# Gated attention and token mixing in one block of the program, with row norms and shifted inputs of the mixing made elsewhere

## The chip, the core and the metric

The kernel runs on one core of a Trainium2 chip. Time is the device time of one execution in microseconds, the median of three. The core has five engines with a queue of instructions each: TensorE (PE; its weight loads are listed as PEld), VectorE (DVE), ScalarE (ACT), GpSimd (POOL) and SyncE (SP), which here only issues transfers. They meet through semaphores: an instruction waits until a counter has reached a value, and counts another up when it is done.

## The reference, cut to what matters

The model is two layers over 8 batches of 512 tokens with 256 channels, each of attention and a feed-forward part: gated attention, token mixing, Hedgehog attention, mixture of experts. Every part is applied to the normalised rows of x, and its output is normalised and added to x. The change concerns the first two. `_ln` and `_layernorm` take away a row's mean and divide by its standard deviation.

```python
# gated attention (first part), its end
out = gate * (qo + lo)
out = out @ Wo.T + bo
return _ln(out, ln2_w, ln2_b)

# token mixing (second part), on the normalised rows of x
x_prev = jnp.concatenate([jnp.zeros((B, 1, C), x.dtype), x[:, :-1, :]], axis=1)
xr = mu_r * x + (1.0 - mu_r) * x_prev
xk = mu_k * x + (1.0 - mu_k) * x_prev
r = jax.nn.sigmoid(jnp.einsum('btc,dc->btd', xr, W_r))
k = jnp.einsum('btc,dc->btd', xk, W_k)
k_act = jnp.square(jax.nn.relu(k))
out = r * jnp.einsum('btc,dc->btd', k_act, W_v)
```

## The kernel before, in words

x stays in on-chip memory for the whole kernel: 128 partitions, and for each of the 8 batches four tiles of 128 tokens by 256 channels. Each part of a layer is a block of the program of its own. A block ends when all engines have come to its end, and none starts the next one before. The order on each engine is the order in which the code is written; the loops over the batches run on the chip, with the first and the last batch written out apart. There is no scheduler.

A row norm has three steps. `Norm.stats` on VectorE takes bn_stats of the four tiles and turns them into mean and variance with seven small instructions. `Norm.root` on GpSimd (L140) takes the variance to the power -0.5; where ScalarE applies the norm, `root_shift` also multiplies by the mean (L146). Then either `Norm.apply` on VectorE (L169) or `Norm.scaled` on ScalarE (L150) writes the normalised tile, four instructions a batch. `s.z` is the one buffer for the normalised input of a batch.

Gated attention (`gau_layer`): in each batch VectorE makes the z of the next one (`front_stats`, `front_norm`), TensorE transposes it (L527), and the norms of a batch's output (`rest_stats`, `rest_norm`, `rest_affine`, `rest_add`) lie in the next batch. For the last batch they stand behind the loop, with nothing else in the queues but the statistics and z of mixing's batch 0 (`ahead_stats`, `ahead_norm`). Then a barrier clears the semaphores.

Mixing (`mix_layer`), for batch b:

- TensorE: K product of xkT (L801), R product of xrT (L807), transposes of z(b+1) into banks 0 and 1 (L793), KV product (L818).
- ScalarE: norm of y(b-1) into zn (L150), Relu of K (L706), Sigmoid of R (L711), copy of the transposed z(b+1) into zT (L699), one column to the right, with a zero ahead.
- GpSimd: root for z(b+1), square of Relu(K) into kaT (L685), root and shift for y(b).
- VectorE: statistics of x(b+1), z(b+1) (L169), x += zn of batch b-1 (L764), shift: dT = difference of zT and zT one column on (L745), xkT and xrT = mu * dT + zT (L749); gate: y = KV * r (L757), statistics of y(b).
- SyncE: issues the weight loads of Hedgehog (`HedgehogLoads.issue`), 24 transfers, once at the block's start.

Of the kernel before, what the change touches and what calls it, by code (L numbers as in the profile page):

```python
# [22 lines left out]
P = 128  # L23
# [75 lines left out]
class Norm:  # L99
# [62 lines left out]
    def ahead_norm(self, nc, s, steps):  # L162
        steps.eng.wait_ge(s.ahead_rstd, s.aheads)
        for t in range(TT):
            steps.did(self.apply(nc, s.z[:, t * D:(t + 1) * D], tile_of(s.x, 0, t), t))
        steps.settle()

# [5 lines left out]
def gau_layer(nc, s, w):  # L173

    x, nm, bank, ident = s.x, s.norm, s.bank, s.ident
    with ExitStack() as ctx:
        sb = lambda n, shape, d=F32: ctx.enter_context(nc.sbuf_tensor("gau_" + n, shape, d))
        sems = []

        def sem(n):  # L180
            sems.append(ctx.enter_context(nc.semaphore("gau_" + n)))
            return sems[-1]

        wqk = Split(sb, "wqk", [P, KC, 2 * QK])
        wv = Split(sb, "wv", [P, KC, H])
        wg = Split(sb, "wg", [P, KC, H])
        wo = Split(sb, "wo", [P, EC, D])
        cos, sin = sb("cos", [P, T]), sb("sin", [P, T])
        turn = sb("turn", [P, P])
        ln1 = sb("ln1", [P, 2, KC])  # L190
        bqk = sb("bqk", [P, 1])
        gamma, beta = sb("gamma", [P, 2]), sb("beta", [P, 2])
        bg = sb("bg", [P, EC])
        bv_row = sb("bv_row", [P, H])
        bo_row = sb("bo_row", [P, D])
        ln2 = sb("ln2", [P, 2, D])
# [12 lines left out]
        k_tok = sb("k_tok", [P, TT, P])
        sim = sb("sim", [P, TT, GROUP])  # L210
        att = sb("att", [P, TT, P])
        kv = sb("kv", [P, H])
        lq = sb("lq", [QK, T])
        gT = sb("gT", [P, EC, T])
        oT = Split(sb, "oT", [P, EC, T])
        y = sb("y", [P, TT, D])
        zn = sb("zn", [P, TT, D])
        wz = sb("wz", [P, TT, D])
        rel_dram = nc.dram_tensor("rel_dram", (2 * GROUP,), F32, kind="Internal").ap()

        w_early, w_vec, w_rows, w_small = sem("w_early"), sem("w_vec"), sem("w_rows"), sem("w_small")
        w_late = [sem(f"w_late_{n}") for n in ("v", "g", "o")]
        pos_in, rel_out, rel_in = sem("pos_in"), sem("rel_out"), sem("rel_in")
        x_first, x_rest = sem("x_first"), sem("x_rest")
        fill = sem("fill")
        dve_step = s.steps.sem
        var_ready, rstd_ready = sem("var_ready"), sem("rstd_ready")
        z_ready, zT_done = sem("z_ready"), sem("zT_done")
        w_high, w_low, xn_high, xn_low, o_high, o_low = (sem(n) for n in (
# [8 lines left out]
        y_moved, zn_ready, wz_ready = sem("y_moved"), sem("zn_ready"), sem("wz_ready")  # L238

        b_out = [bank[3], bank[4], bank[2], bank[7]]  # L240
        block = ctx.enter_context(nc.Block())

        @block.sync
        def _(sp):
# [22 lines left out]
        def _(pool):  # L267
# [1825 lines left out]
```

## Time and profile before

| | us |
|---|---|
| median of 3 runs | 1274.29 (1272.7 to 1274.62) |
| profiled execution | 1273.8 |
| its span | 1272.0 |
| TensorE busy in it | 1001.6 (79%) |
| VectorE | 863.9 (68%) |
| ScalarE | 495.8 (39%) |
| GpSimd | 477.9 (38%) |
| mean granted TensorE clock | 0.897 |

The span is the time from the first to the last instruction; the profiled execution's own time is 1.8 us more. The stages follow each other: gated attention up to 310, mixing from 311 to 450, Hedgehog attention from 450, then the mixture of experts. Busy shares of the whole say little about one of them, so it is read by stretches. A granted clock of 1.00 is 2.4 GHz, of 0.50 is 1.2 GHz.

### The profile page before, as it was taken

What the parts mean: (1) busy time and instruction counts of PE and PEld (TensorE: products, weight loads), DVE (VectorE), ACT (ScalarE), POOL (GpSimd) and SP (SyncE); (2) the same over time, 40 slices, a digit from 0 to 9 for tenths busy, and PEclk for the clock granted to TensorE, in tenths of its full rate; (3) what the DMA queues carried; (4) which work ended last, traced back from release to release, by engine and by line L of the source; (5) the groups of instructions that cost most, each with busy time, mean ns of one, the idle gap of its engine ahead of it and who ended that gap; (6) DMA issues with size and microseconds to landing.
All of it is one profiled execution on the core that took longest, in us unless ns stands there. A gap on an engine that the chain in (4) does not pass through costs nothing. (4 is left out here: it accounts for less than half of the span.)

```text
span 1272.0 us, 23472 instructions
## 1 busy us (share of the span) xinstructions
PE 1001.6 (79%) x8739; PEld 805.0 (63%) x8739; DVE 863.9 (68%) x2131; ACT 495.8 (39%) x893; POOL 477.9 (38%) x389
## 2 busy tenths in 40 slices
PE   5999999993877659898889988480189999999920
PEld 4666666662655547776677766480078888888820
DVE  5788888877788757786688765647656655665317
ACT  4333333330233235555555554230044444444314
POOL 1221122221222235455455542300227666665343
PEclk9999999996998979999999999555589999999965
DMA  7000000001000000000000000540115455543256
GB/s 253 1 1 0 0 0 0 0 1 41 1 0 0 0 1 2 3 2 1 0 0 0 0 1 2 187 140 1 60 59 112 110 110 106 104 105 61 31 100 197
DMA packets 51726, 56.97 MB, mean 45 GB/s; under 512 B 11348, under 2 KB 43605, under 8 KB 51669
## 3 DMA queue, kind: packets, MB, share of 16 engines
q1 hardware_dynamic: 37794, 37.97, 9.2%
q0 software_dynamic: 12288, 17.05, 8.2%
q10 hardware_dynamic: 1586, 1.19, 0.3%
q8 instruction: 37, 0.61, 0.2%
q14 instruction: 21, 0.16, 0.0%
HBM read 35.09 MB, written 21.10 MB: 44 GB/s over the span
## 5 line engine op out<-in xcount | busy, mean ns | idle before, releaser
L140 POOL TENSOR_TENSOR ln_rstd<-ln_var,ln_mhalf 128x4 f32<-128x4 f32 x72 | 78.2, 1086 | 375.7 <-DVE ln_var L134 375.7
L1525 POOL DMA_INDIRECT acc_dram<-moe_o,moe_mine x64 | 107.4, 1679 | 113.1 <-ACT moe_o L1571 96.1
L1777 DVE TENSOR_TENSOR moe_h<-bank,moe_gate 128x512 f32<-128x512 f32 x64 | 44.2, 691 | 100.7 <-PE bank L87 100.7
L946 POOL TENSOR_TENSOR hh_feat<-hh_ex,hh_rtot 128x1024 f32<-128x1024 f32 x32 | 62.0, 1936 | 122.1 <-DVE hh_rtot L1135 122.1
L1516 POOL DMA_INDIRECT moe_got<-z_dram,moe_mine x64 | 70.9, 1107 | 96.6 <-DVE moe_mine L1742 77.4
L85 PE MATMUL bank<-moe_rh,moe_wl 128*128 128x512 f32 x256 | 102.6, 401 | 1.5 <-issue 1.5
L86 PE MATMUL bank<-moe_rl,moe_wh 128*128 128x512 f32 x256 | 100.9, 394 | 0.0
L87 PE MATMUL bank<-moe_rh,moe_wh 128*128 128x512 f32 x256 | 100.8, 394 | 0.0
L85 PE MATMUL bank<-moe_wh,moe_hl 128*128 128x256 f32 x256 | 73.0, 285 | 0.0
L86 PE MATMUL bank<-moe_wl,moe_hh 128*128 128x256 f32 x256 | 72.5, 283 | 0.0
L87 PE MATMUL bank<-moe_wh,moe_hh 128*128 128x256 f32 x256 | 72.5, 283 | 0.0
L1581 ACT ACTIVATE moe_gate<-bank 128x512 f32<-128x512 f32 x64 | 38.3, 599 | 85.7 <-PE bank L87 85.7
L85 PEld LDWEIGHTS bank<-moe_rh,moe_wl 128*128 128x128 f32 x256 | 48.8, 191 | 11.8 <-issue 1.8
L1235 PE MATMUL bank<-ident,hh_feat 128*128 128x128 f32 x256 | 38.2, 298 | 22.6 <-ACT hh_yT L1004 17.1
L87 PEld LDWEIGHTS bank<-moe_rh,moe_wh 128*128 128x128 f32 x256 | 48.7, 190 | 10.5
L86 PEld LDWEIGHTS bank<-moe_rl,moe_wh 128*128 128x128 f32 x256 | 48.9, 191 | 9.5
L121 DVE BATCH_NORM_STATS2 ln_stats<-x 128x6 f32 (+1 forms) x128 | 44.8, 413 | 12.7 <-PEq L875 6.3
L86 PEld LDWEIGHTS bank<-moe_wl,moe_hh 128*128 128x128 f32 x256 | 49.1, 192 | 0.3
L85 PEld LDWEIGHTS bank<-moe_wh,moe_hl 128*128 128x128 f32 x256 | 49.1, 192 | 0.3
L87 PEld LDWEIGHTS bank<-moe_wh,moe_hh 128*128 128x128 f32 x256 | 49.1, 192 | 0.0
L1049 ACT ACTIVATE hh_att<-bank 128x512 f32<-128x512 f32 x64 | 34.7, 595 | 36.4 <-PE bank L1246 36.4
L937 POOL TENSOR_TENSOR hh_ex<-hh_p,hh_pmax 128x512 f32<-128x512 f32 x32 | 33.9, 1059 | 38.6 <-DVE hh_pmax L1127 36.5
(275 smaller groups left out, 2982.7 us busy)
## 6 DMA issues: line engine op xcount, KB each, us to landing
moe_raw<-in_w SPq DMA_DIRECT2D x24, 512.0 KB, 5.0
x<-in_x SPq DMA_DIRECT2D x8, 512.0 KB, 11.6
z_dram<-moe_o SPq DMA_DIRECT2D x8, 512.0 KB, 4.4
acc_dram<-moe_zeros SPq DMA_DIRECT2D x8, 512.0 KB, 5.0
cl_y<-acc_dram SPq DMA_DIRECT2D x8, 512.0 KB, 4.7
out<-cl_y SPq DMA_DIRECT2D x8, 512.0 KB, 3.2
moe_got<-z_dram,moe_mine POOLq DMA_INDIRECT x64, 2.8
acc_dram<-moe_o,moe_mine POOLq DMA_INDIRECT x64, 3.8
```

What stands on the lines that cost most here:

```text
L85: nc.tensor.matmul(out, sl, mh, start=first, stop=False)
L86: nc.tensor.matmul(out, sh, ml, start=False, stop=False)
L87: return nc.tensor.matmul(out, sh, mh, start=False, stop=last)
L121: steps.did(nc.vector.bn_stats(self.st[:, t, :], tiles[t]))
L140: pool.tensor_tensor(self.rstd[:, :], self.var[:, :], self.mhalf[:, :], ALU.pow).then_inc(rstd_ready, 1)
L946: pool.tensor_tensor(feat[:, par, :].rearrange("p (h e) -> p h e", e=HD), ex[:, :, :, :].rearrange("p h s e -> p (h s) e"), rtot[:, :, :]. ...
L1049: nc.scalar.activation(att[:, r, :, :], b_sc[r][:, :].rearrange("p (c i) -> p c i", c=FC), ACT.Relu).then_inc(odd_ready, 1)
L1235: mm = nc.tensor.transpose((b_fq, b_fk)[i][:, c * P:(c + 1) * P], feat[:, par, f:f + P], ident[:, :])
L1516: pool.indirect_dma_start(got[:, e % 2, j, :], None, s.z_dram, rows_of(e, j))\
L1525: pool.indirect_dma_start(s.acc_dram, rows_of(e, j), o[:, j, :], None, compute_op=ALU.add)\
L1581: nc.scalar.activation(gate[:, q % 2, :], bank[2 + q % 2][:, :], ACT.Silu).then_inc(gate_ready, 1)
L1777: nc.vector.tensor_tensor(h[:, q % 2, :], bank[4 + q % 2][:, :], gate[:, q % 2, :], ALU.mult)\
```

## The change

Both parts now stand in one block (`front`). `gau_layer` and `mix_layer` no longer open blocks; they build functions for each engine, and the attention's functions call those of mixing at their end. The buffers of mixing lie over those of attention, so mixing's first ones share their place with attention's early ones (past with lin and lcos, for one). The semaphores are cleared once, behind mixing.

- The last attention batch makes the z of mixing's batch 0 where the others make the next z, TensorE transposes it there, and ScalarE and VectorE make its shifted inputs ahead of the attention's last output.
- The attention's last norms are written between the first steps of mixing on VectorE and GpSimd.
- zT and dT are gone. ScalarE writes `past` = (1 - mu) * (transposed z, one column to the right) straight from the bank, for each of mu_k and mu_r (L724 of the new kernel), and VectorE makes xkT and xrT = mu * bank + past (L786). Banks 0 and 1 are read by both, one after the other.
- z of batches 1 to 7 is applied by ScalarE (`norm_z`) with the statistics taken two batches ahead; a third `Norm` is added.
- TensorE transposes z(b+1) between the K and R products, not between R and KV.
- GpSimd takes the root of y(b-1) between the two squares of batch b.
- Hedgehog's loads are issued by SyncE behind mixing's, in the attention's first batch. Their maps are cleared by GpSimd there too.

```diff
--- before.py
+++ after.py
+        body(B - 1, last=True)
+        s.mix.open_pool(pool)
+        root(3 * B - 1)
+        s.mix.square(pool, 0)
+        scale_ln2(B - 1)
+        root(3 * B)
+        s.mix.gpsimd(pool)
...
-            rest_stats(B - 1)
-            s.norm2.ahead_stats(nc, s, steps)
-            rest_norm(3 * B - 1)
-            s.norm2.ahead_norm(nc, s, steps)
-            rest_affine(B - 1)
-            rest_add(B - 1, 3 * B)
+        rest_stats(B - 1)
+        rest_norm(3 * B - 1)
+        s.mix.vector(dve, steps, lambda: rest_affine(B - 1), lambda: rest_add(B - 1, 3 * B))
...
+    def move_past(act, b):
+
+        for k in range(KC):
+            act.wait_ge(zT_done, KC * b + k + 1)
+            for j in range(2):
+                nc.scalar.activation(past[:, j, k, 1:T], bank[k][:, 0:T - 1], ACT.Identity,
+                                     scale=rest_mu[:, 1 - j, k:k + 1]).then_inc(past_ready, 1)
+
+    def norm_z(act, b):
+        act.wait_ge(shift_ready, b)
+        act.wait_ge(zT_done, KC * b)
+        for t in range(TT):
+            nz.scaled(nc, z[:, t * D:(t + 1) * D], tile_of(x, b, t), t).then_inc(z_ready, 1)
...
+    def shift(dve, j, b):
+
+        dst, ready = ((xkT, xk_ready), (xrT, xr_ready))[j]
+        for k in range(KC):
+            dve.wait_ge(past_ready, 2 * KC * b + 2 * k + 2)
+            nc.vector.scalar_tensor_tensor(out=dst[:, k, :], in0=bank[k][:, :], scalar=mu[:, 1 - j, k:k + 1],
+                                           in1=past[:, j, k, :], op0=ALU.mult, op1=ALU.add).then_inc(ready, 1)
...
+    def vector(dve, steps, affine, add):
+
+        shift(dve, 0, 1)
+        stats_z(steps, 2)
+        affine()
+        dve.wait_ge(r_done, HALVES)
+        shift(dve, 1, 1)
+        gate(dve, 0, first=True)
+        add()
+        stats_y(dve, steps, 0)
```

The loop of GpSimd, with the root of y between the squares:

```diff
+        def body(b, last=False):
+            pool.wait_ge(k_ready, KC * b + 1)
+            pool.tensor_tensor(kaT[:, 0, :], kT[:, 0, :], kT[:, 0, :], ALU.mult).then_inc(ka_ready, 1)
+            root_y(pool, b - 1)
+            pool.wait_ge(k_ready, KC * b + 2)
+            pool.tensor_tensor(kaT[:, 1, :], kT[:, 1, :], kT[:, 1, :], ALU.mult).then_inc(ka_ready, 1)
+            if not last:
+                root_z(pool, b + 2)
```

In what order the instructions stand, at three places. First TensorE, in one turn of the mixing loop, before:

```order
L826 ISA
L801 MATMUL bank<-mix_xkT,mix_wk 128x512 x4
L807 MATMUL bank<-mix_wr,mix_xrT 128x256 x8
L790 ISA
L793 MATMUL bank<-ident,z 128x128 x8
L818 MATMUL bank<-mix_wv,mix_kaT 128x256 x8
```

and now:

```order
L896 ISA
L868 REGISTER_ALU
L871 MATMUL bank<-mix_xkT,mix_wk 128x512 x4
L856 ISA
L859 MATMUL bank<-ident,z 128x128 x8
L882 MATMUL bank<-mix_wr,mix_xrT 128x256 x8
L890 MATMUL bank<-mix_wv,mix_kaT 128x256 x8
```

The instructions are the same; the transposes moved ahead of the R product.

Rows that read ISA or REGISTER_ALU set up addresses and semaphore values for the turn. Second VectorE, in one turn of the mixing loop, from the end of the statistics of x to the shifted inputs, before:

```order
L134 TENSOR_SCALAR ln_var<-ln_v 128x4
L169 TENSOR_SCALAR z<-x,ln_mean,ln_rstd 128x256 x4
L763 ISA
L764 ISA
L764 TENSOR_TENSOR x<-x,mix_zn 128x1024
L744 ISA
L745 TENSOR_TENSOR mix_dT<-mix_zT 128x512
L744 REGISTER_ALU
L745 TENSOR_TENSOR mix_dT<-mix_zT 128x512
L57 REGISTER_ALU
L749 SCALAR_TENSOR_TENSOR mix_xkT<-mix_dT,mix_mu,mix_zT 128x512 x2
L749 SCALAR_TENSOR_TENSOR mix_xrT<-mix_dT,mix_mu,mix_zT 128x512 x2
```

and now, from the start of the turn (the statistics' middle rows are left out):

```order
L786 SCALAR_TENSOR_TENSOR mix_xkT<-bank,mix_mu,mix_past 128x512
L785 REGISTER_ALU
L786 SCALAR_TENSOR_TENSOR mix_xkT<-bank,mix_mu,mix_past 128x512
L121 ISA
...
L134 TENSOR_SCALAR ln_var<-ln_v 128x4
L840 ISA
L786 SCALAR_TENSOR_TENSOR mix_xrT<-bank,mix_mu,mix_past 128x512 x2
L804 ISA
L805 ISA
L805 TENSOR_TENSOR x<-x,mix_zn 128x1024
```

z and the two dT are gone, the two multiply-adds for xkT stand ahead of the statistics of x and those for xrT behind, and both read a bank.

Third ScalarE, from the attention's last copies to mixing's first Sigmoid, before:

```order
L353 ACTIVATE gau_oT_high<-gau_oT 128x512 x4
L176 UNCONDITIONAL_BRANCH
L694 UNCONDITIONAL_BRANCH
L721 ACT_TABLE_LOAD
L699 ACTIVATE mix_zT<-bank 128x512 x2
L706 ACTIVATE mix_kT<-bank 128x512 x2
L711 ACTIVATE mix_r<-bank 128x512 x2
```

and now:

```order
L351 ACT_TABLE_LOAD
L354 ACTIVATE gau_oT_high<-gau_oT 128x512 x4
L724 ACTIVATE mix_past<-bank,mix_rest_mu 128x511 x4
L150 ACTIVATE z<-x,ln_shift,ln_rstd 128x256 x4
L750 ACTIVATE mix_kT<-bank 128x512 x2
L724 ACTIVATE mix_past<-bank,mix_rest_mu 128x511 x4
L760 ACTIVATE mix_r<-bank 128x512 x2
```

The table load moved ahead of the attention's last copies, two copies became four scaled ones, and norms of z were added.

## Rows read from the trace of the kernel before

**Rows 1.** Stretches: us, busy of PE, PEld, DVE, ACT, POOL, clock, DMA.
```profile
226.00:260.00 34.00, 31.52 (x181) 23.36 (x180) 28.67 (x69) 12.89 (x21) 8.22 (x6) 1.00 0.00 0
293.00:311.00 18.00, 0.00 (x0) 0.02 (x1) 15.31 (x47) 0.02 (x1) 5.62 (x5) 0.59 0.00 0
399.00:415.00 16.00, 12.37 (x46) 9.17 (x45) 13.60 (x34) 5.20 (x10) 4.30 (x5) 0.89 0.00 0
```

**Rows 2.** Waits in mixing, 334 to 432: us, times, longest.
```profile
PE bank L793 <- DVE z L169: 22.0, 6, 4.3
...
DVE z L169 <- POOL ln_rstd L140: 6.7, 6, 1.1
```

**Rows 3.** Groups in mixing, 334 to 432: busy us, mean ns, idle before.
```profile
L169 DVE TENSOR_SCALAR z<-x,ln_mean,ln_rstd 128x256 f32 x24 | 17.1, 773 | 6.7 <-POOL ln_rstd L140 6.7
...
L685 POOL TENSOR_TENSOR mix_kaT<-mix_kT 128x512 f32<-128x512 f32 x12 | 12.7, 1080 | 1.7 <-ACT mix_kT L706 1.7
L150 ACT ACTIVATE mix_zn<-mix_y,ln_shift,ln_rstd 128x256 f32<-128x256 f32 x24 | 12.4, 588 | 51.8 <-POOL ln_shift L146 51.8
...
L745 DVE TENSOR_TENSOR mix_dT<-mix_zT 128x512 f32<-128x512 f32 x12 | 8.2, 692 | 3.4 <-ACT mix_zT L699 3.3
...
L764 DVE TENSOR_TENSOR x<-x,mix_zn 128x1024 f32 x6 | 7.3, 1212 | 0.0
L699 ACT ACTIVATE mix_zT<-bank 128x512 f32<-128x512 f32 x12 | 7.1, 599 | 14.2 <-PE bank L793 14.1
L711 ACT ACTIVATE mix_r<-bank 128x512 f32<-128x512 f32 x12 | 6.4, 587 | 0.0
```

**Rows 4.** Order of time on VectorE, start us and us: z.
```profile
354.36 2.83 DVE L169 TENSOR_SCALAR z<-x,ln_mean,ln_rstd 128x256 f32 x4 [1.12 <-POOL ln_rstd L140]
...
419.11 2.82 DVE L169 TENSOR_SCALAR z<-x,ln_mean,ln_rstd 128x256 f32 x4 [1.12 <-POOL ln_rstd L140]
```

**Rows 5.** Order of time on VectorE at the end of batch 0.
```profile
329.04 1.41 DVE L749 SCALAR_TENSOR_TENSOR mix_xrT<-mix_dT,mix_mu,mix_zT 128x512 f32<-128x512 f32 x2
330.36 1.28 DVE L757 TENSOR_TENSOR mix_y<-bank,mix_r 128x512 f32<-128x512 f32 x2
331.68 1.41 DVE L121 BATCH_NORM_STATS2 ln_stats<-mix_y 128x6 f32<-128x256 f32 x4
...
334.18 1.41 DVE L121 BATCH_NORM_STATS2 ln_stats<-x 128x6 f32 x4
```

**Rows 6.** Order of time on TensorE in batch 0.
```profile
311.01 1.94 PE L793 MATMUL bank<-ident,z 128*128 128x128 f32 x8 [18.82 <-PEq L615]
...
321.60 3.62 PE L807 MATMUL bank<-mix_wr,mix_xrT 128*128 128x256 f32 x16
325.06 1.04 PE L793 MATMUL bank<-ident,z 128*128 128x128 f32 x8
325.93 3.62 PE L818 MATMUL bank<-mix_wv,mix_kaT 128*128 128x256 f32 x16
329.38 1.02 PE L801 MATMUL bank<-mix_xkT,mix_wk 128*128 128x512 f32 x2
```

**Rows 7.** Order of time on TensorE in batches 1 and 2.
```profile
332.82 3.62 PE L807 MATMUL bank<-mix_wr,mix_xrT 128*128 128x256 f32 x16
340.76 1.97 PE L793 MATMUL bank<-ident,z 128*128 128x128 f32 x8 [4.32 <-DVE z L169]
342.52 4.46 PE L818 MATMUL bank<-mix_wv,mix_kaT 128*128 128x256 f32 x16
```

**Rows 8.** Order of time on VectorE in attention batch 6.
```profile
246.13 1.38 DVE L169 TENSOR_SCALAR z<-x,ln_mean,ln_rstd 128x256 f32 x4 [1.12 <-POOL ln_rstd L140]
...
257.98 0.69 DVE L476 TENSOR_TENSOR gau_y<-bank,gau_bo_row 128x512 f32<-128x512 f32 x1 [2.01 <-PE bank L87]
```

**Rows 9.** The same batch on ScalarE: first copy out of bank 0.
```profile
251.87 0.76 ACT L328 ACTIVATE gau_xnT<-bank,gau_ln 128x512 f32<-128x512 f32 x1
```

**Rows 10.** Order of time on VectorE in the attention's tail.
```profile
292.23 0.69 DVE L476 TENSOR_TENSOR gau_y<-bank,gau_bo_row 128x512 f32<-128x512 f32 x1 [2.13 <-PE bank L87]
...
308.80 1.23 DVE L414 TENSOR_TENSOR x<-x,gau_zn 128x1024 f32<-128x1024 f32 x1
```

**Rows 11.** Order of time on GpSimd: root and shift of y.
```profile
335.27 0.20 POOL L146 TENSOR_TENSOR ln_shift<-ln_mean,ln_rstd 128x4 f32<-128x4 f32 x1
```

**Rows 12.** Order of time on VectorE where Hedgehog starts.
```profile
450.09 1.22 DVE L1182 TENSOR_REDUCE hh_row_sum<-hh_rows 128x4 f32<-128x1024 f32 x1 [0.33 <-PEq L640]
```

More of the change, by code:

```diff
@@ L160, in ahead_root @@
         self.root(pool, s.ahead_rstd)
[L162 to L166, printed above, removed]
     def apply(self, nc, out, in_, t):
@@ L667, in _ @@
         def _(sp):
[L668 removed]
+            gau.sync(sp)
         @block.gpsimd
         def _(pool):
[L672 to L687 removed]
@@ L689, in _ @@
[L689 to L692 removed]
+            gau.gpsimd(pool)
         @block.scalar
         def _(act):
[L696 to L714 removed]
@@ L716, in norm_y @@
-            def norm_y(b):
-                act.wait_ge(yshift_ready, b + 1)
-                for t in range(TT):
-                    nm2.scaled(nc, zn[:, t, :], y[:, t, :], t).then_inc(zn_ready, 1)
-            nc.scalar.preload_act_table(ACT.Sigmoid)
-            move_zT(0)
-            body(0, first=True)
-            with act.Fori(1, B - 1) as b:
-                body(b)
-            body(B - 1, last=True)
-            norm_y(B - 1)
+            gau.scalar(act)
         @block.vector
         def _(dve):
-            steps = s.steps.on(dve)
@@ L762, in rest @@
-            def rest(b):
-                dve.wait_ge(zn_ready, TT * b + TT)
-                nc.vector.tensor_tensor(batch_of(x, b), batch_of(x, b),
-                                        zn[:, :, :].rearrange("p t c -> p (t c)"), ALU.add).then_inc(sum_ready, 1)
-            def body(b, first=False, last=False):
-                if not last:
-                    front_stats(b + 1)
-                    front_norm(b + 1)
-                if not first:
-                    rest(b - 1)
-                if not last:
-                    shift(b + 1)
-                gate(b)
@@ L777, in _ @@
-            dve.wait_ge(w_in, W_IN)
-            dve.wait_ge(fill, 1)
-            shift(0)
-            body(0, first=True)
-            steps.loop(1, B - 1, body, KC + 2 * Norm.STATS_STEPS)
-            nm.ahead_stats(nc, s, steps)
-            body(B - 1, last=True)
-            rest(B - 1)
+            gau.vector(dve)
         @block.tensor
         def _(pe):
-            def trans_z(b, first=False):
-                if not first:
-                    pe.wait_ge(z_ready, TT * b)
-                for k in range(KC):
-                    for t in range(TT):
-                        last = nc.tensor.transpose(bank[k][:, t * P:(t + 1) * P],
-                                                   z[:, t * D + k * P:t * D + (k + 1) * P], ident[:, :])
-                    last.then_inc(zT_done, 1)
@@ L823, in _ @@
-            trans_z(0, first=True)
-            pe.wait_ge(w_in, W_IN)
-            body(0, first=True)
-            with pe.Fori(1, B - 1) as b:
-                body(b)
-            body(B - 1, last=True)
+            gau.tensor(pe)
+    first = min(sem.num for sem in sems)
+    assert sorted(sem.num for sem in sems) == list(range(first, first + len(sems)))
+    nc.all_engine_barrier(sems_to_clear=range(first, first + len(sems)))
 class HedgehogLoads:
```

1090 lines of the change are left out of this document (587 added, 503 removed).

## The prediction

> **What bounds the kernel now.** I read four views, in this order: busy time by stretch, then who waited for whom in the mixing stage, then the groups of instructions there, then the order of time on VectorE, TensorE and at the two borders of the stage.
>
> The first shows three kinds of stretch [rows 1]. In gated attention TensorE is busy 31.5 of 34 us at clock 1.00, so it sets the pace. From 293 to 311 TensorE and ScalarE do nothing and VectorE is alone with the tail of the last batch's norms. In mixing VectorE is busy 13.6 of 16 us, TensorE 12.4 at a granted clock of 0.89. Nothing outside these stretches is touched by the change.
>
> In mixing a batch lasts (419.11 - 354.36) / 4 = 16.19 us [rows 4], and each starts with VectorE writing z: TensorE's longest wait is for z, 22.0 us in six batches [rows 2]. Ahead of z VectorE itself waits for the root, 6.7 / 6 = 1.1 us [rows 2]. Writing z takes 0.773 us a tile [rows 3] where the same instruction takes 1.38 / 4 = 0.35 in the attention stage [rows 8]: GpSimd squares k at that moment. So VectorE's queue is the ring: statistics, wait, z, x add, shift, gate, statistics, all in a row.
>
> **Part 1, the mixing loop.** I price each engine's batch after the change.
>
> VectorE loses the wait (1.1), z (about 2.8 [rows 4]) and the two differences dT (2 x 0.692 [rows 3], 1.3 net of overlap). It keeps two sets of statistics (at most 334.18 - 331.68 = 2.5 each), the gate (331.68 - 330.36 = 1.32), four multiply-adds (330.36 - 329.04 = 1.32 a pair) [rows 5] and the x add (1.21 [rows 3]). Sum 5.0 + 1.3 + 2.6 + 1.2 = 10.2 us. The multiply-adds now take their first input from a bank; no row has one of this size with a bank. The gate, of the same size and with a bank, lies at 0.66 a piece, as the multiply-adds do now: I take no difference.
>
> ScalarE gets four norms of 0.588 more (eight in all, 4.7), keeps two Sigmoid (0.587 each [rows 3]) and two Relu, which read a bank as they do (0.6), and makes four scaled copies of a bank for the two copies zT that go. A scaled copy has no row. Below stands the plain copy, 0.599 [rows 3], above it the attention's copy with scale and bias, 0.76 [rows 9]; I take 0.69. Sum 4.7 + 2.4 + 2.8 = 9.9, and 9.5 to 10.2 at the ends: under TensorE's time either way.
>
> GpSimd: two squares (1.08 each [rows 3]) and two roots with shift (335.47 - 334.18 = 1.3 [rows 5, 11]): 4.8.
>
> TensorE does the same work: R 325.06 - 321.60 = 3.46, transposes 0.87, KV 3.45 [rows 6], K 332.82 - 329.38 = 3.44 [rows 6, 7]. Sum 11.2 us at full clock. What is missing to 16.19 is the wait for z (3.7) and the low clock behind it: after that wait the transposes last 1.97 and KV 4.46 [rows 7], against 0.87 and 3.45 without it [rows 6].
>
> So TensorE becomes the longest queue. Rings across engines: z for batch b+2 is made a batch ahead (statistics, root 1.3, four norms 2.1, and then a whole batch until its transposes), slack about 1.5 us. The tightest ring is K, first transposes (0.45), two scaled copies (1.3), VectorE's whole queue (10.2), root and shift of y (1.3), the second square of the next batch, which stands behind that root in GpSimd's queue (1.1), KV (3.5): with K's 3.4 and half a microsecond of hand-offs 21.8 us, over two batches, thus 10.9 each. It is under 11.2, but barely. I take 11.4 a batch.
>
> On ScalarE against VectorE the row shows 0.588 for a norm on ScalarE against 0.773 on VectorE in this stage, and 0.35 where GpSimd is quiet. The Trainium skill (ScalarE: Activation LUTs, Rules for kernel authors) puts additions and multiplications on VectorE; by that rule the move loses 4 x (0.59 - 0.35) = 1 us of engine time a batch, 8 us were ScalarE on the path. Here ScalarE has over 1 us to spare, so the rule leaves the sum as it is.
>
> **Part 2, the join.** Today TensorE's last attention product ends at 292.2 [rows 10] and its next instruction starts at 311.01, after VectorE's tail and a barrier (308.80 + 1.23 = 310.03, so 0.98) [rows 6, 10]. After the change the last attention batch also has the z of mixing's batch 0, as the other seven have the next z; body 6 shows the pattern (z at 246.13, copies out of the banks from 251.87 [rows 8, 9]). One batch later, at +34.3 (292.23 - 257.98 [rows 8, 10]), ScalarE makes the scaled copies from 286.2 to 288.9, VectorE the shifted inputs until 290.9. K(0) starts when the output product ends, 292.3.
>
> Then the pipeline fills slowly. Statistics of batch 1 end at 293.3, root 1.3, norms 2.1: transposes at 297, 1.2 us late; R and KV end at 305. From 294.6 VectorE has, in a row: attention's statistics 2.4, apply 2.8 (GpSimd squares beside it), shift 1.3, statistics 2.4, affine 1.2, statistics 2.4, shift 1.3, gate 1.3, apply and add 2.6, statistics 2.4, with a wait about 316. K(1) runs from 305, but the z of batch 2 waits on GpSimd behind the attention's last root (309.3), so its transposes come at 312.8; KV(1) waits for the root of y(0) and starts at 318.3. K(2) starts at 321.8. For the low clock behind these two gaps (4 us, 1 us) I add 1.5 us, by the T and KV of rows 7.
>
> Other moved work: the ScalarE table load (its 1.3 us now stands in the last attention batch, where ScalarE waits for TensorE), the clearing of the maps, and the 24 Hedgehog loads, which SyncE issues right behind the mixing weights. The DMA share is 0.00 in the attention stretch [rows 1], so it hides them; if they stood in the way of x they would cost some us once.
>
> **Part 3, the end.** K(2) to K(7): 5 x 11.4 = 57, so K(7) at 378.8, or 380.3 with the clock's 1.5. K, R, KV without transposes 10.4; half a gate and statistics 3.2, root 1.3, norms 2.1, x add 1.2, hand-offs 0.3: 398.8; barrier 1.0: 399.8. Today Hedgehog starts at 450.09 [rows 12]. **Saving 50.3 us.** The profiled execution took 1273.8 (span 1272.0 and 1.8 around it), 0.5 under the median of 1274.29; 1273.8 - 50.3 = **1223.5 us**. By parts: 8 batches x 4.8 = 38, and 12 of the 18 idle microseconds at the join, the rest being worked off between the first two batches.
>
> **Rivals.**
>
> *A, TensorE sets the loop at 11.2 to 11.9*: 1219 to 1228, 63%.
>
> *B, the ring of hand-offs sets it.* The ring had 0.5 us for ten hand-offs; a scaled copy at 0.76, a slower square, or norms queued behind Relu would push it past TensorE. At 13.0 a batch, 5 x 1.6 = 8, and 2 more in the two batches of the join: 1233.5. For it: it is within 3% of TensorE's time on paper. Against it: it runs over two batches, so half of each excess counts. 17%.
>
> *C, GpSimd holds up VectorE.* z's writing doubled in length beside the square (2.8 against 1.38 [rows 4, 8]). If what stands beside the two squares now is stretched by their whole length, VectorE has 10.2 + 2.2 = 12.4, and 7 x 1.0 = 7 us are lost: 1230.5. Against it: what stands there are statistics and multiply-adds, not the instruction that was stretched. 12%. The Trainium skill (SBUF — State Buffer, Who interferes with whom) says that a VectorE instruction in a two-port mode, or with two SBUF inputs, contends with GpSimd, and one with a single SBUF input does not; z's row agrees. By that rule only the x add is still exposed, for at most one square (1.1 us a batch), which VectorE's 1 us of idle time takes up: no loss.
>
> *D, slower: TensorE stays at its lower clock.* The rows show 1.00 where TensorE is busy 31.5 of 34 us, 0.59 where it rests and 0.89 where it pauses each batch [rows 1]. A loop bound by TensorE has no other slack: at 1.2 GHz a batch is 22.4 us (the transposes' 1.94 at 311.01 against 0.87 [rows 6]), eight make 177 from 292.3, and with the tail of 8 the stage ends about 478: 1302, 28 slower. It decides from a batch of 18.6 us on, that is a granted clock under 0.6 all through. Denser work has only raised the clock in the rows: 3%.
>
> *E, faster than A*: the join fills quicker than I let it, K(2) at 316: 1217. 5%.
>
> **How the numbers follow.** The likeliest is A: 1223.5. B and C reach to 1236; below, E to 1216. So 1216 to 1236. What can be told from no change is 0.2%, 2.5 us: only D is slower (3%), a mixture of D and A that lands within 0.2% gets 1%, and faster has 96%.
>
> **What would show it.** Right: between two K products about 11.4 us; TensorE's wait for z gone; granted clock 1.00 from 325 to 390; VectorE idle about 1 us a batch, waiting for the scaled copies; scaled copies of 0.69; first mixing product at 292 to 293; a gap of about 4 us ahead of the transposes of batch 2; Hedgehog at 399 to 400. Wrong: a batch of 12.5 or more with TensorE waiting for the square (B) or x adds and multiply-adds over 1.3 and 0.75 (C); a granted clock of 0.5 (D). The sum would be wrong in silence if the stages behind moved: their 822 us from Hedgehog's start to the end should stay as they are within 1 us.

## The result, and the profile after

The changed kernel takes **1221.2 us** (1219.3 to 1222.9, 4 runs) against 1274.0 for the kernel before on the same chip: ratio 0.9592, 95% interval 0.9579 to 0.9606, that is 52.8 us less. The prediction was 1223.5. The profiled execution took 1221.2, its span 1219.4.

Busy time by stretch (us of stretch and its length, busy PE, PEld, DVE, ACT, POOL, clock, DMA), after:

```profile
226.00:260.00 34.00, 31.58 (x182) 23.31 (x181) 28.63 (x69) 12.96 (x21) 8.23 (x6) 1.00 0.00 0
293.00:311.00 18.00, 14.96 (x58) 9.63 (x56) 16.29 (x53) 6.45 (x12) 8.75 (x9) 1.00 0.00 0
334.00:382.00 48.00, 48.00 (x201) 35.17 (x200) 41.19 (x116) 34.13 (x65) 17.19 (x23) 1.00 0.00 0
382.00:400.00 18.00, 7.79 (x36) 6.40 (x35) 11.63 (x32) 6.99 (x12) 6.51 (x11) 0.79 0.00 1
```

Attention is as it was. In the 18 us in which TensorE did nothing [rows 1] it is busy 15. In mixing it is busy 48.00 of 48, with the clock at 1.00 (0.89 before). TensorE in order of time, after:

```profile
292.96 3.59 PE L871 MATMUL bank<-mix_xkT,mix_wk 128*128 128x512 f32 x8
297.51 1.07 PE L859 MATMUL bank<-ident,z 128*128 128x128 f32 x8 [0.96 <-ACT z L150]
...
305.33 3.60 PE L871 MATMUL bank<-mix_xkT,mix_wk 128*128 128x512 f32 x8
313.23 1.43 PE L859 MATMUL bank<-ident,z 128*128 128x128 f32 x8 [4.31 <-ACT z L150]
314.45 5.01 PE L882 MATMUL bank<-mix_wr,mix_xrT 128*128 128x256 f32 x16
319.30 3.62 PE L890 MATMUL bank<-mix_wv,mix_kaT 128*128 128x256 f32 x16
322.75 3.60 PE L871 MATMUL bank<-mix_xkT,mix_wk 128*128 128x512 f32 x8
```

From there on there is no wait: the K products start at 333.97, 345.18, 356.40, 367.62 and 378.83, 11.22 us apart (16.19 before [rows 4]), each time K 3.4, transposes 0.9, R and KV 3.45. What the engines wait for in that loop (us in all, times, longest), after:

```profile
POOL mix_kaT L702 <- ACT mix_kT L750: 18.1, 5, 6.8
POOL ln_rstd L140 <- DVE ln_var L134: 12.3, 7, 2.8
ACT z L150 <- POOL ln_shift L146: 7.4, 4, 1.9
DVE mix_xkT L786 <- ACT mix_past L724: 4.6, 8, 0.8
```

Everybody waits but TensorE, whose 22 us of waiting for z [rows 2] are gone. ScalarE's groups in the loop (busy us, mean ns, idle before), after:

```profile
L724 ACT ACTIVATE mix_past<-bank,mix_rest_mu 128x511 f32<-128x511 f32 x16 | 9.7, 692 | 0.0
L150 ACT ACTIVATE z<-x,ln_shift,ln_rstd 128x256 f32 x16 | 8.3, 590 | 7.4 <-POOL ln_shift L146 7.4
```

The scaled copies take 0.692 us, a norm on ScalarE 0.590. Where the stage ends (GpSimd's root, ScalarE's norms, VectorE's x add, then the first instruction of Hedgehog), after:

```profile
392.61 1.01 POOL L140 TENSOR_TENSOR ln_rstd<-ln_var,ln_mhalf 128x4 f32<-128x4 f32 x1 [5.35 <-DVE ln_var L134]
393.93 2.07 ACT L150 ACTIVATE mix_zn<-mix_y,ln_shift,ln_rstd 128x256 f32<-128x256 f32 x4 [6.54 <-POOL ln_shift L146]
396.04 1.23 DVE L805 TENSOR_TENSOR x<-x,mix_zn 128x1024 f32<-128x1024 f32 x1 [3.51 <-ACT mix_zn L150]
398.38 1.22 DVE L1299 TENSOR_REDUCE hh_row_sum<-hh_rows 128x4 f32<-128x1024 f32 x1 [1.11 <-PEq L945]
```

Hedgehog starts at 398.38 instead of 450.09 [rows 12]: 51.7 us. From there to the end it is 821.0 us, 0.9 less than the 821.9 before, which is within the scatter of those stages (see x5).

### The profile page after: what moved, and what is told of

It reads as the page before. It is cut to its first block and busy times, and to the rows that moved or that the text cites. A ratio compares the mean times of both kernels' runs of the same rounds, so it can differ in the third digit from the quotient of the medians.

```text
span 1219.4 us, 23483 instructions
## 1 busy us (share of the span) xinstructions
PE 989.9 (81%) x8739; PEld 797.3 (65%) x8739; DVE 834.5 (68%) x2089; ACT 519.5 (43%) x937; POOL 478.7 (39%) x396
## 5 line engine op out<-in xcount | busy, mean ns | idle before, releaser
L85 PEld LDWEIGHTS bank<-moe_rh,moe_wl 128*128 128x128 f32 x256 | 48.5, 189 | 11.7 <-issue 1.8
```

The lines of the kernel that those rows point to most:

```text
L85: nc.tensor.matmul(out, sl, mh, start=first, stop=False)
```

## The experiments

All are edits of the changed kernel, and "period" is the distance of K products in the middle of the loop. The numbers in brackets are the ratio to the kernel before, run beside each of them, with its 95% interval; that kernel's own medians lie between 1272.2 and 1274.5. Two theories stood against each other. **The longest queue**: VectorE's instructions took too long, and taking them off lets TensorE set the pace. **The order**: what counted is that z is made two batches ahead, the transposes stand first, and the root is not waited for. Rival C of the prediction (GpSimd holds up VectorE) was open as well, and how much of the gain is the join's.

**x1, the join undone.** Attention's tail, the barrier and a block of its own for mixing, with the new loop:

```diff
-        s.mix.vector(dve, steps, lambda: rest_affine(B - 1), lambda: rest_add(B - 1, 3 * B))
+        rest_affine(B - 1)
+        rest_add(B - 1, 3 * B)
...
+        block = ctx.enter_context(nc.Block())
```

> The changed kernel with the join undone: attention's tail and the barrier stand as before the change, and mixing opens in a block of its own with the new loop. What the join is worth is read as the difference to the changed kernel (1221.2 us). By the prediction's own split (38 us in the loop, 12 at the join) it takes 1233. By the two traces: mixing's first transposes come at 311.0 again, K(0) at about 315.5, and batch 1 waits for its z, made only then, so K(2) starts at about 341 to 342 where the changed kernel has 322.75; that is 19 us, 1240, with K(2) to K(7) still 11.2 us apart. A rival, that the new loop needs the join to get its lead of two batches, would give a longer period too (12 or more) and 1245 or over.

Measured: 1237.9 (0.9721, 0.9698 to 0.9744). TensorE of x1 (the last row is cut off by the end of the stretch shown; K(7) has all 8 products):

```profile
310.17 1.94 PE L844 MATMUL bank<-ident,z 128*128 128x128 f32 x8 [18.11 <-PEq L929]
314.78 6.72 PE L856 MATMUL bank<-mix_xkT,mix_wk 128*128 128x512 f32 x8 [2.67 <-DVE mix_xkT L771]
...
340.94 3.60 PE L856 MATMUL bank<-mix_xkT,mix_wk 128*128 128x512 f32 x8
397.02 3.17 PE L856 MATMUL bank<-mix_xkT,mix_wk 128*128 128x512 f32 x7
```

K(2) stands where the reading by the two traces put it, though the median lies between the two forecasts, 1233 and 1240, and the period is still 11.22, (397.02 - 340.94) / 5: the new loop doesn't need the join. Hedgehog starts at 416.56, so the join is worth 18.2 us of the stage, and the loop 450.09 - 416.56 = 33.5. (The medians differ by 16.7; they scatter by some 2 us, see below.) Joined, K(0) starts 21.8 us earlier, and 3.6 of these are given back until K(7): the two gaps of batches 1 and 2, with the low clock behind them, cost 7.3 us over seven steps of 11.22, and x1's own start costs 3.7, most of it K(0) at the lower clock (6.72 for 3.60).

**x2, z on VectorE again; x3, the old shift; x23, both.** In x3 ScalarE makes one copy zT and VectorE the differences dT; in all three z is made two batches ahead and the transposes stand first.

```diff
 # x2
-            nz.scaled(nc, z[:, t * D:(t + 1) * D], tile_of(x, b, t), t).then_inc(z_ready, 1)
+            nz.apply(nc, z[:, t * D:(t + 1) * D], tile_of(x, b, t), t).then_inc(z_ready, 1)
 # x3
-            nc.vector.scalar_tensor_tensor(out=dst[:, k, :], in0=bank[k][:, :], scalar=mu[:, 1 - j, k:k + 1],
-                                           in1=past[:, j, k, :], op0=ALU.mult, op1=ALU.add).then_inc(ready, 1)
+                s.steps.did(nc.vector.tensor_tensor(dT[:, k, :], zT[:, k, 1:T + 1], zT[:, k, 0:T], ALU.subtract))
+            nc.vector.scalar_tensor_tensor(out=dst[:, k, :], in0=dT[:, k, :], scalar=mu[:, 1 - j, k:k + 1],
+                                           in1=zT[:, k, 0:T], op0=ALU.mult, op1=ALU.add).then_inc(ready, 1)
```

> All as changed, but z of mixing is written by VectorE again (behind the x add, still two batches ahead), and ScalarE has four norms fewer a batch. Theory 1, the longest queue sets the loop: VectorE is busy 9.5 of the 11.2 us of a batch; z adds 1.4 (0.35 a tile) if GpSimd is quiet beside it and 2.8 if it squares, so 10.9 to 12.3 against TensorE's 11.2: between no change and 1.1 us in each of 7 batches, 1221 to 1229, and I take 1224. Theory 2, where z is written is what set the loop before: then the period goes back toward 16.2 and the time toward 1250.

> All as changed, but the shifted inputs are made the old way: ScalarE copies the transposed z once, VectorE takes the difference of the copy and its shift (2 more instructions, 1.3 us) and multiplies and adds from SBUF. VectorE would have 9.5 + 1.3 = 10.8 of 11.2 us, still under TensorE. Theory 1 (longest queue): 1221 to 1224, period 11.2 to 11.6. Rival (the chain transposes, copy, difference, multiply-add, next K product is what gives the step): K of the next batch would start at least 1.3 us later in each batch, 1230 or more.

> Both of the two edits at once: VectorE has all the work that it had before the change (z and the differences), but z is still made two batches ahead, the transposes stand ahead of R, and attention and mixing are joined. Theory 1 (longest queue): VectorE has 9.5 + 1.3 + 1.4 to 2.8 = 12.2 to 13.6 us, a period of about 12.9, so 7 times 1.7 more: 1233. Theory 2 (it was the wait for the root and for z in the order of work, not VectorE's load): about as fast as the changed kernel, under 1226. If the load alone had made the old 16.2 us, the period would return to it: 1255.

Measured: x2 1226.9 (0.9642, 0.9624 to 0.966), period 11.7; x3 1234.4 (0.970, 0.9682 to 0.9719), period 13.0; x23 1245.7 (0.9779, 0.9754 to 0.9803), period 14.3. x2 fell in its range. x3 cost 13 us where the longest queue had foreseen at most 3, and x23 24.5 where it had foreseen 12. x23 also speaks against the order as the only cause, which would have left it under 1226, and against the load as the only one, which would have given 1255. VectorE's groups in x3 (busy us, mean ns) show why:

```profile
L788 DVE SCALAR_TENSOR_TENSOR mix_xkT<-mix_dT,mix_mu,mix_zT 128x512 f32<-128x512 f32 x8 | 8.9, 1151 | 0.1
L788 DVE SCALAR_TENSOR_TENSOR mix_xrT<-mix_dT,mix_mu,mix_zT 128x512 f32<-128x512 f32 x8 | 5.7, 749 | 0.0
L127 DVE TENSOR_TENSOR ln_sq<-ln_dif 128x4 f32<-128x4 f32 x7 | 3.5, 493 | 0.2
```

In order of time, GpSimd's square, VectorE's pair of multiply-adds and the K product that needs it, and then GpSimd's root and shift for the next z, in x3:

```profile
360.16 1.03 POOL L705 TENSOR_TENSOR mix_kaT<-mix_kT 128x512 f32<-128x512 f32 x1
360.18 2.23 DVE L788 SCALAR_TENSOR_TENSOR mix_xkT<-mix_dT,mix_mu,mix_zT 128x512 f32<-128x512 f32 x2
...
364.87 3.60 PE L873 MATMUL bank<-mix_xkT,mix_wk 128*128 128x512 f32 x8
364.91 1.40 POOL L140 TENSOR_TENSOR ln_rstd<-ln_var,ln_mhalf 128x4 f32<-128x4 f32 x1 [3.72 <-DVE ln_var L134]
...
366.39 0.91 POOL L146 TENSOR_TENSOR ln_shift<-ln_mean,ln_rstd 128x4 f32<-128x4 f32 x1
```

The same instruction takes 0.749 us where no square runs beside it and 1.151 on average where one does; the pair that starts with the square lasts 2.23 instead of 1.41. VectorE is then busy 46.1 of 48 us. SBUF is the on-chip memory that holds every tensor but the banks. In the kernel before, with the same two inputs in SBUF, this pair fell into a quiet moment (0.749 each). In the changed kernel, where the first input is a bank, it takes 0.751, and it does so beside the square:

```profile
351.17 1.04 POOL L705 TENSOR_TENSOR mix_kaT<-mix_kT 128x512 f32<-128x512 f32 x1
351.75 0.75 DVE L786 SCALAR_TENSOR_TENSOR mix_xkT<-bank,mix_mu,mix_past 128x512 f32<-128x512 f32 x1 [0.40 <-ACT mix_past L724]
```

The hold-up goes the other way too. GpSimd's root and shift for z take 1.01 and 0.20 us in the changed kernel. In x3 they take 1.40 and 0.91: the root runs beside the other two multiply-adds (364.70 to 366.11) and the shift beside the x add (366.03 to 367.25), with which it ends. So z comes 1.1 us later. The Trainium skill (SBUF — State Buffer, Who interferes with whom) says that a VectorE instruction with two inputs in SBUF contends with a GpSimd instruction that reads SBUF, while one with at most one such input, outside its two-port modes, doesn't; these rows agree.

**x6, x3 with the squares on ScalarE.** This takes GpSimd's square away and leaves VectorE's instructions as in x3.

```diff
-            pool.tensor_tensor(kaT[:, 0, :], kT[:, 0, :], kT[:, 0, :], ALU.mult).then_inc(ka_ready, 1)
+                nc.scalar.activation(kaT[:, m, :], kT[:, m, :], ACT.Square).then_inc(ka_ready, 1)
```

> The kernel with the old shift (x3, 1234.4 us) with one more edit: the squares of k are made by ScalarE (2 more activations a batch, 1.2 us) and GpSimd makes none. In x3 the first two multiply-adds, both inputs in SBUF and a square of GpSimd beside them, took 1.151 us on average against 0.749 for the other two, and the little square of the statistics 0.493 against 0.16. Theory C (GpSimd's squares hold up VectorE where it reads two inputs from SBUF): they come down to 0.75 and 0.16, VectorE's batch of 13.05 us loses 0.8 and 0.7 and comes to 11.5, and the kernel to about 1223 (1221.5 to 1226). Rival (the two differences and the chain through them cost the 13 us by themselves): multiply-adds stay slow or the batch stays near 13, 1232 or more; ScalarE, with 9.5 us a batch, is not the bound either way.

Measured: 1227.7 (0.9643, 0.9627 to 0.9659), period 12.4. VectorE's group of the multiply-adds in x6:

```profile
L786 DVE SCALAR_TENSOR_TENSOR mix_xkT<-mix_dT,mix_mu,mix_zT 128x512 f32<-128x512 f32 x6 | 4.2, 749 | 0.1
```

What TensorE and VectorE wait for in x6, from 334 to 380, and ScalarE's squares in order of time:

```profile
PE bank L859 <- ACT z L150: 4.0, 4, 1.0
DVE mix_dT L783 <- ACT mix_zT L717: 3.6, 3, 1.2
...
353.66 1.14 ACT L746 ACTIVATE mix_kaT<-mix_kT 128x512 f32<-128x512 f32 x2
```

The multiply-adds are back at 0.749, as theory C had it. Half of x3's loss is gone (6.8 of 13.2 us), but the median lies 1.7 above my range: VectorE isn't the bound now (41.9 of 48 us), TensorE waits 1 us a batch for z. In order of time the ring of one batch reads: transposes at 352.86, copies zT from 354.70 (behind Relu and the two squares on ScalarE), dT 355.31 after a wait of 1.18, multiply-adds, statistics of the next x 358.00 to 360.4, root, norms, transposes at 365.31. I hadn't drawn this ring of one batch. That the old shift alone would lengthen it is not shown, since it holds two other terms. The squares, which this edit put ahead of zT, take 1.14 us there, as long as VectorE waits for zT. And the root and shift for z still last 1.40 and 0.91, held up by multiply-adds and x add as in x3. So how the other 6.4 us divide between the old shift's length, this hold-up and the place of the squares stays open.

**x4, transposes behind R as before.**

```diff
             pe.wait_ge(xr_ready, KC * b + KC)
-            if not last:
-                trans_z(pe, b + 1)
             pe.wait_ge(r_ready, HALVES * b)
...
                     mm.then_inc(r_done, 1)
+            if not last:
+                trans_z(pe, b + 1)
```

> All as changed, but TensorE makes the transposes of the next batch behind R, as before the change, and not ahead of it. By the ring of rival B (K, transposes, scaled copies, VectorE's queue, root, second square, KV: 21.8 us over two batches) R's 3.45 us now lie inside it: 25.3 / 2 = 12.6 a batch, or 1.4 us more in 6 batches, 1230. If the ring is not where the loop's next limit lies, TensorE stays the bound and it takes 1221 to 1223.

Measured: 1233.7 (0.9692, 0.9675 to 0.9709). The steps of the K products alternate: 11.7, 15.4, 11.2, 15.8 us. Every second KV waits, and two of them then run at a lower granted clock (0.56 from 345.4 to 348.0, 0.62 from 372.4 to 375.0, 1.00 ahead of the waits). TensorE of x4:

```profile
335.31 3.60 PE L871 MATMUL bank<-mix_xkT,mix_wk 128*128 128x512 f32 x8
...
345.44 5.38 PE L890 MATMUL bank<-mix_wv,mix_kaT 128*128 128x256 f32 x16 [2.21 <-POOL mix_kaT L705]
350.66 3.60 PE L871 MATMUL bank<-mix_xkT,mix_wk 128*128 128x512 f32 x8
358.42 3.62 PE L890 MATMUL bank<-mix_wv,mix_kaT 128*128 128x256 f32 x16
```

This is rival B's ring over two batches. With R inside it I had 25.3 us for two, and 1230; two steps now take 26.6 and 27.0. The difference is the clock: 5.38 for a KV of 3.62 adds 1.76, and 25.3 + 1.8 = 27.1. The ring was drawn right and its price left out what a wait does to the product behind it. Only the place of eight transposes keeps it off TensorE's path in the changed kernel.

**x5, the root of the gated rows behind both squares.**

```diff
-            root_y(pool, b - 1)
             pool.wait_ge(k_ready, KC * b + 2)
             pool.tensor_tensor(kaT[:, 1, :], kT[:, 1, :], kT[:, 1, :], ALU.mult).then_inc(ka_ready, 1)
+            root_y(pool, b - 1)
```

> All as changed, but GpSimd takes the root of the gated rows behind both squares of a batch and not between them. In the steady loop TensorE has no wait, so nothing is won there (1221.2); at the join the second square of batch 1 no longer waits for the statistics of batch 0, so KV(1) can start up to 1.5 us earlier than at 319.3, but K(2) waits for VectorE, which is full until 326.9: 0 to 1.5 us faster. A rival, that the later root makes ScalarE's norms and the Sigmoid late (1.1 us) and so the gate: up to 1.1 us a batch slower, 1226.

Measured: 1218.9 (0.9579, 0.956 to 0.9598; the changed kernel's interval overlaps). The trace says that almost nothing moved in mixing: K(0) at 293.64, K(2) at 323.13, K(7) at 379.21, so K(0) to K(7) takes 85.6 us for 85.9. The two profiled spans differ by 2.9 us, and 1.8 of it lie behind Hedgehog's first projection: from there to the end it is 807.7 us here, 809.5 in the changed kernel, and between 807.7 and 811.8 in all fourteen traces, whose code there is the same. So a median says little about an edit worth 2 us; the stage's own times do.

**x7, attention's tail spread over mixing's batches 0 to 4; x9, with two of its pieces on GpSimd.** In the changed kernel VectorE is busy from 293.8 to 326.9 with one gap of 1.1 us, and 12.6 us of it go to the last attention batch's output and norms, whose result is first read in mixing's batch 5. The edit also puts the root for z of batch 2 ahead of attention's last root on GpSimd, and the root of the gated rows behind both squares.

```diff
+        s.mix.vector(dve, steps, {
+            0: lambda: rest_norm(3 * B - 1),
+            1: affine,
+            2: lambda: nm.stats(nc, steps, [y[:, t, :] for t in range(TT)], var_ready),
+            3: apply,
+            4: add})
```

> The changed kernel with attention's tail spread: of the last attention batch's norms only the first statistics stay ahead of mixing's loop; apply, affine, statistics, apply and x add are done one by one behind mixing's batches 0 to 4 (x of batch 7 is first read behind batch 4), GpSimd's part likewise; statistics of mixing's batch 1 stand between its first shifted inputs, those of batch 2 ahead of the shift of batch 1, and the root of the gated rows stands behind both squares. The loops of VectorE and GpSimd are written out, since the pieces differ. Theory (the join lost time because VectorE was full from 293.8 to 326.9): K(0) to K(7) would take 7 x 11.22 = 78.5 us and not 85.9, if VectorE's idle 1.3 to 2 us a batch take the pieces: up to 7.3 us faster, 1214; since the pieces of 1.2 to 2.4 us don't always fit, I expect 1214 to 1217. Rival (VectorE has no room in the loop: the pieces, 7.6 us, are only moved): no change, 1220 to 1222, or slower if the written-out loops cost code loading.

> The spread tail (x7, 1218.0 us) with two of VectorE's five pieces, the affine's addition and the x add of batch 7 (1.2 us each), given to GpSimd, which is busy under 7 of 16 us. In x7 the K products came 11.22 us apart up to K(3) and then up to 12.9 apart, TensorE waiting for z of two batches ahead (4.1 us in all from 334 on), with VectorE busy 15.4 of 16 us. Theory (VectorE's queue is full because of the pieces): 2.4 us less work on it lets K(7) start at 372 to 373 and not 374.7: 1.5 to 2.5 us faster than x7, 1215.5 to 1216.5. Rival (GpSimd's longer operations stand beside VectorE's x add and the statistics' small operations and stretch them, and delay roots): no gain, 1218 or more.

Measured: x7 1218.0 (0.9565, 0.9548 to 0.9581), x9 1221.1 (0.9596, 0.958 to 0.9612). Stretches of x7:

```profile
300.00:332.00 32.00, 31.88 (x136) 23.48 (x135) 31.13 (x84) 21.83 (x42) 15.99 (x17) 1.00 0.00 1
332.00:380.00 48.00, 45.44 (x189) 33.34 (x189) 45.80 (x129) 30.57 (x59) 20.36 (x24) 1.00 0.00 0
```

The longest of its waits for z, on TensorE:

```profile
342.98 1.09 PE L880 MATMUL bank<-ident,z 128*128 128x128 f32 x8 [1.51 <-ACT z L150]
```

The gaps of batches 1 and 2 are gone, and smaller ones appear once VectorE has no room: K(7) at 374.73 instead of 378.83, 4.1 of the 7.3 us; the median lies 1 us above my range of 1214 to 1217. That VectorE was full need not be the whole cause. In the changed kernel the statistics for z of batch 2 are done at 305.1, and TensorE waits 4.31 us for this z, but GpSimd stands at attention's last root, waits there for statistics done at 308.7 and takes both roots in a row:

```profile
308.81 1.98 POOL L140 TENSOR_TENSOR ln_rstd<-ln_var,ln_mhalf 128x4 f32<-128x4 f32 x2 [4.88 <-DVE ln_var L134]
```

In x7 the root for batch 2 starts at 301.28. How much of the gain is GpSimd's order and how much VectorE's room is not shown, as no run has one without the other. x9 should have given VectorE room (1215.5 to 1216.5) and lost instead. GpSimd, then TensorE, in order of time in x9:

```profile
336.00 1.01 POOL L140 TENSOR_TENSOR ln_rstd<-ln_var,ln_mhalf 128x4 f32<-128x4 f32 x1 [7.17 <-DVE ln_var L134]
336.97 1.04 POOL L724 TENSOR_TENSOR mix_kaT<-mix_kT 128x512 f32<-128x512 f32 x1
...
339.15 6.74 PE L916 MATMUL bank<-mix_wv,mix_kaT 128*128 128x256 f32 x16 [3.44 <-POOL mix_kaT L726]
```

I had also put attention's last root one batch earlier into GpSimd's queue. It waits there 7.2 us for VectorE's statistics, a square that has its k since 332 stands behind it, and KV waits 3.4 us and then lasts 6.74 instead of 3.62 (granted clock 0.50 from 339.1 to 342.0). These 6.6 us are more than the 4.7 by which x9's K(7) (379.38) is later than x7's; what the pieces on GpSimd are worth by themselves is not shown, since the edit held two things.

**x10, the opening of Hedgehog in mixing's tail; x11, x9 and x10 and the last norms shared by two engines.**

```diff
         body(B - 1, last=True)
+        pe.wait_ge(hh.z_ready, 1)
+        pe.wait_ge(k_ready, KC * B)
+        for k in range(KC):
+            for t in range(TT):
+                last = nc.tensor.transpose(bank[2 + k][:, t * P:(t + 1) * P],
+                                           z[:, t * D + k * P:t * D + (k + 1) * P], ident[:, :])
...
```

> The changed kernel, its mixing stage unchanged, but the opening of the next stage (Hedgehog) is done in mixing's last microseconds: TensorE, idle from 389 to 399.6, makes the 8 transposes of batch 0 and the 22 products of its weights there, GpSimd copies z and VectorE centres the weight rows ahead of that, ScalarE loads the table for Exp ahead of the last norms. In the changed kernel the first product of Hedgehog's projections starts at 409.88, 11.5 us after the stage's first instruction (398.4); of these the transposes and weight products fill 399.5 to 408.5. What is left behind the barrier are five copies on ScalarE (0.6 each) and five subtractions on VectorE (0.69): about 4 us. So 6.5 to 7.5 us faster than the changed kernel: 1214. Rival (the pieces delay mixing's own tail: VectorE's 3.4 us of rows stand ahead of the last gate): then 2 to 3 us of it are lost, 1217.

> All that seemed to gain together: the spread tail of attention with two pieces on GpSimd (x9), the opening of Hedgehog in mixing's tail (x10), and the last batch's norms shared (VectorE makes two of the four tiles from the root as soon as it is there, ScalarE the other two, and the x add goes by halves), which saves 1.5 us by the durations of the changed kernel's tail (root to end of x add 4.7 us, then 3.2). If the three add up: 1221.2 - 5.2 - 7.0 - 1.5 = 1207.5; if VectorE's tail work collides, up to 3 us more, 1210.5.

Measured: x10 1216.3 (0.9564, 0.9548 to 0.958), x11 1215.1 (0.9549, 0.9533 to 0.9564). In x10 Hedgehog's first projection starts at 404.09, not 409.88. That is 5.8 us, 1.2 less than the 7 hoped for, since the weight rows stood ahead of the last gate, as the rival said. (0.5 of the 5.8 lie ahead of K(7), so the opening itself gave 5.3.) VectorE of x10:

```profile
388.95 1.22 DVE L835 TENSOR_TENSOR hh_rows<-hh_rows,hh_row_mean 128x1024 f32<-128x1024 f32 x1
390.09 1.28 DVE L801 TENSOR_TENSOR mix_y<-bank,mix_r 128x512 f32<-128x512 f32 x2
```

(The gate's second half was at 389.37 in the changed kernel, and the statistics behind it at 390.10, here 391.41.) And the first products, behind 9.2 us without one, now run at half clock (0.63 for 0.40 us, granted clock 0.50 from 404 to 406). x11 missed its 1207.5 by 7.5: it carried x9's misplaced root, here worth 5.2 (KV waits 3.44 and lasts 5.38 for 3.62), and the opening gives 5.3 (x10) and not 7.0.

**x12, what had worked, with both mistakes mended.** x7's spread with the first norms of the tail on ScalarE; the rows ahead of the x add, where VectorE waited; the last norms shared.

```diff
+            if end:
+                rows_ahead(dve)
             rest(dve, b - 1)
-            if end:
-                rows_ahead(dve)
             gate(dve, b)
```

> The spread tail without its longer GpSimd operations (x7, 1218.0 us), with the first of VectorE's pieces (the first norms of attention's last rows, 2.1 us beside a square) made by ScalarE between mixing's batches 0 and 1, where it is idle, and the other four one batch earlier; the opening of Hedgehog in mixing's tail as in x10, but with VectorE's centring of the weight rows ahead of the x add and not of the gate, in the 1.9 us in which x7's VectorE waits for ScalarE's norms there; and the last batch's norms shared by both engines as in x11. Theory: VectorE's queue is what is left between the loop and TensorE's 11.22 us. Then K(7) starts 1 to 1.7 us earlier than x7's 374.7, the opening of Hedgehog gives x10's 4.9 us and up to 1.3 of what its late gate took back, the shared norms 1.2: 1218.0 - 1.3 - 5.5 - 1.2 = 1210 us, 1208.5 to 1212. Rival (x9's lesson holds here too: any new work on an engine between the loop's steps delays a square or a root): nothing from the first part and 1 to 2 us lost, 1213.

Measured: **1207.8 us** (1206.9 to 1208.1, 5 runs; 0.9476, 0.9463 to 0.9489), under its range and 13.4 under the changed kernel. TensorE of x12:

```profile
302.90 3.60 PE L930 MATMUL bank<-mix_xkT,mix_wk 128*128 128x512 f32 x8
...
329.68 1.09 PE L918 MATMUL bank<-ident,z 128*128 128x128 f32 x8 [0.76 <-ACT z L150]
...
372.67 3.60 PE L930 MATMUL bank<-mix_xkT,mix_wk 128*128 128x512 f32 x8
383.00 1.04 PE L964 MATMUL bank<-ident,z 128*128 128x128 f32 x8
...
395.25 0.77 PE L85 MATMUL bank<-hh_wqk_high,hh_xT_low 128*128 128x512 f32 x1 [6.83 <-DVE hh_wv_low L1313]
```

Three small waits for z are left (1.8 us in all). K(7) starts 6.2 us and Hedgehog's first projection 14.6 us earlier than in the changed kernel. Of both, 1.3 us lie ahead of K(0), whose start varies from 291.7 to 293.7 among the traces of the joined kernels; from K(0) to K(7) it takes 81.0 us for 85.9, and 78.5 would be seven steps of 11.22.

## Why the prediction was right, and where its steps were not

- **The loop.** TensorE at 11.2 us by its own work was right to 0.02 (11.22); the 0.2 I put on top for hand-offs didn't come, which makes 1 us in five batches. Clock 1.00, no wait for z, scaled copies 0.692 (0.69), VectorE waiting 4.6 us in 4.3 batches (1 each): as forecast.
- **ScalarE's load was oversized.** I multiplied single durations (0.588 a norm, 9.9 us a batch). Four in a row take 2.07, as each starts before the last one ends, and the engine is busy 34.1 of 48 us, 8.0 a batch.
- **The old shift was undersized.** I priced the two differences at 1.3 us of VectorE's time. That holds in a quiet moment only. x3 shows that in the new order the old form costs 13 us. On VectorE the differences take 1.3 us a batch, the multiply-adds 0.8 more beside the square, and the small square of the statistics up to 0.8 more; x6 takes the squares away from GpSimd and half of the 13 is gone. Rival C was given to the wrong instruction: the x add never met a square, the multiply-adds would have, had they not been moved to the bank by the same change. The rule by which I left only the x add exposed also covers the small instructions of the statistics, which read two inputs from SBUF; I passed over them. They are what was left of C in the changed kernel, now and then:

```profile
381.42 1.04 POOL L702 TENSOR_TENSOR mix_kaT<-mix_kT 128x512 f32<-128x512 f32 x1 [6.77 <-ACT mix_kT L750]
381.55 0.94 DVE L127 TENSOR_TENSOR ln_sq<-ln_dif 128x4 f32<-128x4 f32 x1
```

- **The join, in detail.** K(0) 292.96 (forecast 292.3), transposes of batch 1 297.51 (297), K(1) 305.33 (305), transposes of batch 2 313.23 after 4.3 us of waiting (312.8, 4), KV(1) 319.30 (318.3), K(2) 322.75 (321.8). The low clock (granted 0.77 from 313.2 to 314.4, 0.71 to 319.3, 1.00 from there) cost 1.8 us on the products behind the gap (transposes 1.43 for 1.04, R(1) 5.01 for 3.62), where I had 1.5. The cause of the gap, a root waiting behind attention's last one on GpSimd, was as drawn.
- **The split of the gain was wrong.** I wrote 38 us for the loop ("8 batches x 4.8") and 12 for the join. x1 shows 33.5 and 18.2. Between eight batches there are seven steps, and the first of them took 13.47 us before, not 16.19 (K from 315.91 to 329.38). K(0) to K(7) took 112.2 us before and 82.2 in x1: 30; the rest of the loop's share is 2.5 in the tail and 1.1 in the opening. The total didn't suffer, because it was made from the absolute times of part 3 and the split was only put on it. What the moved Hedgehog loads and the moved clearing of the maps are worth has no run of its own.
- **The end.** K(7) at 378.83 (380.3), Hedgehog at 398.38 (399.8), the stages behind 0.9 shorter: 2.3 us under the forecast in all. The 0.9 is scatter, and part of the closeness is luck of this kind: the same stages vary by 4 us between executions.
- **Rival B** was real and near: moving eight transposes back (x4) makes its ring the bound at 13.4 us. **A** held. **D** and **E** did not occur: the clock rose, as the rows with denser work had it, and K(2) was later than E's 316.

The two theories divide the loop's 4.97 us a batch so: order alone, with all the old work on VectorE (x23), 16.19 to 14.34, that is 1.9; the work taken off, the remaining 3.1. Of that, taking off the shift alone gives 2.7 (x23 to x2), taking off z alone 1.3 (x23 to x3), both together 3.1, since TensorE then sets the step. The split holds for this sequence of steps only: once the work is off, the transposes' place alone is worth 2.2 us a batch (x4), more than the whole order gave with the work still on.

## What to carry to other kernels

Count the longest queue first, but price each VectorE instruction by what GpSimd does at that moment in the new order, not where it stood in the old: here an input read from a bank spared a pair of multiply-adds 0.8 us. Do the same for GpSimd's small instructions, if a path runs through them. When a stage's end is joined to the next, look for work that nobody reads for several batches and spread it over them, and never put an instruction that waits ahead of one that is ready on the same queue. Read an edit worth 2 us from the stage's own times, and split a gain by an experiment, not by multiplying a step by a count.

## What the runs showed of the hardware

- An instruction of 128x4 on VectorE with both inputs in SBUF, 0.16 us by itself, lasted 0.94 beside GpSimd's square, and both ended within 0.03 us of each other: it seems to wait for the whole of it. bn_stats (0.41), the gate and the multiply-adds from a bank did not change beside squares.
- In the other direction GpSimd's shift of 128x4, 0.20 us by itself, lasted 0.91 beside VectorE's x add in x3 and ended within 0.05 us of it. Its root lasted 1.40 beside multiply-adds from SBUF, and 1.01 beside those from a bank.
- A wait of TensorE can cost more than its length: KV behind 2.21 and 2.64 us of waiting lasted 5.38 and not 3.62, behind 3.44 us 6.74 (x9) or 5.38 (x11). But behind 2.27 us, in the same x4, it lasted 3.69, and the transposes behind 1.51 us in x7 1.09. What decides between these is open.
